# A six-layer decoder: the loop over the layers written out as straight code

## The edit

The loop over layers 1 to 5 is unrolled while the program is built, for all engines. The layer number is then a Python integer, so that every offset and semaphore count is a constant, and the layer body stands in each program five times. SyncE's separate last layer falls into the same loop: `next_weights` returns at once for it.

```diff
             def later(layer, before):
                 for g in range(NFB):
                     turns(Group(layer, before, g, "layer"))
                     if between and g == 2:
                         between(layer)
 
-            with nc.Fori(0, LAYERS - 2 if between else LAYERS - 1, engines=[eng.engine], hint_back_edge=True) as i:
+            for i in range(LAYERS - 1):
                 later(i + 1, i)
-            if between:
-                later(LAYERS - 1, LAYERS - 2)
             for g in range(2):
                 turns(Group(LAYERS, LAYERS - 1, g, "drain", blocks=False))
```

## What the kernel has to compute

```python
x = x + attn(layernorm(x)); x = x + xattn(layernorm(x), ctx, ctx)
def ffn_ref(x):                      # DEPTH = 6, HEADS = 16, DIM_HEAD = 64, WINDOW = 32
    for i in range(DEPTH):
        x = attn_layer(shift_tokens(x), Wqkv[i], q_scale[i], k_scale[i], Wo[i]) + x
        x = ffn_layer(shift_tokens(x), ln_g[i], ln_b[i], W1[i], b1[i], W2[i], b2[i]) + x
    return x
x = x + ffn_ref(layernorm(x))
# attn_layer: qkv = x @ Wqkv; l2norm, rotary; each window of 32 sees itself and the window before; @ Wo
# ffn_layer:  layernorm; hg = xn @ W1 + b1; (a * gelu(gate)) @ W2 + b2
```

## Where the time went without the edit

| | |
|---|---|
| median of 3 runs | 4078.18 us (4074.81 to 4085.17) |
| the profiled execution's own time | 4088.25 us |
| its span in the profile | 4086.4 us |
| mean granted clock of TensorE | 0.983 |
| TensorE busy | 3755.1 us, 92% of the span |
| ScalarE, VectorE, GpSimd busy | 79%, 77%, 63% |
| instructions in the profile | 141198 |
| instruction queues | 6.06 MB and 1.84 MB |
| chain that ended last | PE 56%, issue 14%, DVE 8%, ACT 7%, POOL 7% |

### Profiler output for the unedited kernel

One profiled execution on the slowest core, in us unless ns is written; L12 is line 12 of the kernel. 1 busy time (PEld: TensorE's weight loads), 2 busy tenths in 40 slices (PEclk: granted clock), 3 DMA queues, 4 the chain that ended last, 5 costly groups with the idle time before them and its releaser, 6 DMA issues.

```text
span 4086.4 us, 141198 instructions
## 1 busy us (share of the span) xinstructions
PE 3755.1 (92%) x51008; PEld 3043.0 (74%) x51008; DVE 3133.3 (77%) x4905; ACT 3230.8 (79%) x8954; POOL 2555.4 (63%) x3259
## 2 busy tenths in 40 slices
PE   5999699996899999999899999999989999899995
PEld 5888688885677777777777777777777777677774
DVE  6999544444788878888888887888888888888883
ACT  4888577774788888888788888888888888888883
POOL 3333332223777777777777777777777777777772
PEclk9999899998999999999999999999999999999998
DMA  2000000000121111211112111121111211111111
GB/s 84 0 0 0 5 0 0 0 0 21 25 53 39 38 33 44 55 36 39 32 42 55 35 36 37 39 58 33 38 40 37 54 38 36 42 32 39 39 34 43
DMA packets 128661, 134.17 MB, mean 33 GB/s; under 512 B 72001, under 2 KB 81474, under 8 KB 127170
## 3 DMA queue, kind: packets, MB, share of 16 engines
q1 hardware_dynamic: 128066, 126.27, 12.8%
HBM read 23.46 MB, written 2.10 MB: 6 GB/s over the span
## 4 chain that ended last, share of the span: by engine, by line
PE 56%; issue 14%; DVE 8%; ACT 7%; POOL 7%; SPq 4%; DMA 3%; ACTq 0%; DVEq 0%; POOLq 0%
PE bank L1403 6%; PE bank L1670 6%; PE bank L1654 5%; PE bank L1631 5%; PE bank L1405 5%; PE bank L1404 5%; PE bank L1681 4%; PE bank L1472 4%; PE bank L1450 3%; DVE tu L1214 3%; ACT P L916 2%; PE bank L1484 2%; SPq L461 2%; POOL rsb L594 2%; PE bank L1510 2%
## 5 line engine op out<-in xcount | busy, mean ns | idle before, releaser
L594 POOL TENSOR_TENSOR rsb<-tu 128x512 f32<-128x512 f32 x768 | 1009.8, 1318 | 191.2 <-DVE tu L1214 129.2
L1214 DVE TENSOR_TENSOR tu<-bank,tabs 128x1024 f32<-128x1024 f32 x768 | 917.9, 1220 | 170.4 <-ACT sq L880 63.5
L916 ACT ACTIVATE P<-bank,nb,rn 128x64 f32<-128x64 f32 x3072 | 959.9, 455 | 7.5 <-POOL nb L616 7.5
L556 POOL TENSOR_TENSOR P<-P,ri 128x512 f32<-128x512 f32 x256 | 266.1, 1039 | 590.1 <-DVE ri L1121 590.1
L1403 PE MATMUL bank<-W_high,yTh 128*128 128x512 f32 x1152 | 535.4, 465 | 57.5 <-DVE tu L1214 30.3
L632 POOL TENSOR_TENSOR P<-P,ri 128x1024 f32<-128x1024 f32 x192 | 367.4, 1913 | 296.7 <-DVE ri L1249 293.9
L1631 PE MATMUL bank<-ident,rsb 128*128 128x128 f32 x3072 | 455.4, 279 | 10.0 <-ACT KT L898 5.7
L1405 PE MATMUL bank<-W_high,yTl 128*128 128x512 f32 x1152 | 459.0, 398 | 5.8 <-issue 5.7
L1404 PE MATMUL bank<-W_low,yTh 128*128 128x512 f32 x1152 | 457.9, 397 | 0.0
L1631 PEld LDWEIGHTS bank<-ident,rsb 128*128 128x128 f32 x3072 | 350.4, 141 | 110.8 <-issue 54.9
L625 POOL TENSOR_TENSOR rsb<-rsb,rn 128x512 f32<-128x512 f32 x384 | 400.8, 1049 | 6.3 <-issue 2.4
(11 more groups left out here) (138 smaller groups left out, 8544.4 us busy)
## 6 DMA issues: line engine op xcount, KB each, us to landing
QP<-PTs SPq DMA_DIRECT2D x672, 64.0 KB, 2.0
V<-PTs SPq DMA_DIRECT2D x672, 64.0 KB, 2.0
W<-attn_w_dram SPq DMA_DIRECT2D x5, 1536.0 KB, 7.0
xs<-XB SPq DMA_DIRECT2D x48, 128.0 KB
xs<-XB SPq DMA_DIRECT2D x48, 127.0 KB
W<-attn_w_dram SPq DMA_DIRECT2D x5, 512.0 KB, 4.1
F<-up_w_dram SPq DMA_DIRECT2D x6, 384.0 KB, 7.4
XA<-x_dram SPq DMA_DIRECT2D x4, 512.0 KB, 6.1
```

Of the source, the lines that this page charges most:

```text
L594: pool.tensor_tensor(r, t[:, 0], t[:, 1, :, ::-1, :], ALU.add).then_inc(C.rsum.sem, 1)
L916: e = act.activation(pv[:, h], SPS[r][:, c * 2 * WIN:(c + 1) * 2 * WIN].rearrange("t (b k) -> t b k", b=2), ACT.Exp, bias=nb[:, r * 8 + c: ...
L1214: dve.tensor_tensor(t, ps, tb, ALU.mult).then_inc(C.rotated.sem, 1)
```

## Measured

Change in run time: +0.34%.

| | before | after |
|---|---|---|
| median | 4075.89 us (9 runs, 4069.93 to 4085.27) | 4091.50 us (9 runs, 4085.71 to 4095.19) |
| ratio | | 1.0034, 95% interval 1.0023 to 1.0045 |
| the profiled execution's own time | 4088.25 us | 4085.71 us |
| its span | 4086.4 us | 4083.9 us |
| instructions in the profile | 141198 | 135337 |

The kernel became slower by 0.34%; 4043 us had been predicted. So the traces serve to see what happens where, and the medians to say what it is worth.

What follows compares the result with a forecast made beforehand. The prediction took TensorE, busy over nine tenths of the time in the six layers, to carry the chain of waits. From 4078 us it took 15 for passages and 20 for groups, giving 4043 us, range 4008 to 4078.

Steps and rivals of the forecast that it cites:

- The first term: Passages between layers, last table load to next layer's first: straight code brings each down to layer 0's, saving 15 us.
- The yardstick: Passage after layer 0, where the loop is only entered: 63.8 us, the level straight code should bring every passage to.
- The second term: Groups within looped layers: 1.0 us more for each of 40 groups, half credited to removing register-computed counts and offsets, 20 us.
- The rival: Long straight program fetched less smoothly, VectorE or TensorE stopping 1 us in each of 40 groups: 4103 us; slower, chance 0.09.

## Review

### Why the prediction was wrong

The kernel went from 4075.89 to 4091.50 us, ratio 1.0034 (1.0023 to 1.0045), where 4043 us and a faster kernel had been forecast. Both terms of the forecast gain failed, and the cost that came in their place stood in the sum at nothing, because layer 0, straight already, was taken to show no such cost.

**The main cause: constants in TensorE's program.** Written straight, TensorE's program loses some 320 register instructions in each layer. With straight code on TensorE alone and loops on the other engines the kernel took 4092.67 us against 4081.43 (1.0031, 1.0018 to 1.0044), a loss as large as the whole. With five copies of TensorE's code that kept the register instructions it took 4068.90 us against 4076.21 (0.9978, 0.9966 to 0.9990). Both have the same loops on the other engines and layer code on TensorE that is never repeated. Between them lie 0.53% by the two ratios, 19 us by the medians, and these come with the constants: with the register instructions gone, 17 more separate semaphore instructions in each layer, and other placements of the code. Which of these it is was not separated. Against the placement alone speaks that five kernels with constants all through TensorE's program, with three sets of placements, came out at ratios of 1.0011 to 1.0037, all above that of the copies with registers, which were timed with one set and on another chip.

**What TensorE does there.** The scores of each of the 32 sequences in each layer are a burst of 128 small weight loads with 128 small matmuls, 256 instructions that go in 1.2 us when nothing stops them. Inside such bursts TensorE stops with all data there, and goes on 1.2 to 1.6 us after a 16 KB piece of code has landed: it waits for code. The time beyond 1.2 us, summed over 160 bursts, was 56.4 us in the trace with straight code on TensorE alone and 26.4 in that of the copies with registers. With constants, the next piece is asked for 0.8 us ahead of the last burst of each group of four sequences, and 3.5 us ahead with registers. Why the request comes later stays open, and so does how much of the 19 us goes this way: no run changed these stops and nothing else.

**The first term, 15 us for the passages, was a misreading.** The prediction took a wait of 5.3 us for a 128x32 VectorE instruction at a layer's start for the stall of VectorE's back edge. In the straight kernel the same instruction takes 5.64 us at 1488.63 us and ends 0.04 us after GpSimd's row of operations, which the splitting of the new weights makes long. It is a wait for GpSimd and did not go away: the four passages took 263.4 us in sum after, 266.5 before. The trace of the kernel before could have told it: the instruction ended at 1993.03 us and GpSimd's last weight split at 1992.99. In the first passage of before it took 0.25 us, and that had been taken for the missing back edge; why it was short there is open. The yardstick was also a low one: the 63.8 us of that first passage, where the loop is only entered, came out at 63.8 to 68.9 us in eleven traces, 68.0 in the straight kernel.

**The second term, 20 us for register work in the groups, had the wrong sign.** The prediction compared four groups of layer 0 (240.7 us) with four of layer 1 (244.9) and gave half of the difference to registers. Layer 1 without registers still took 243.2 us in the trace of after, against 241.9 in layer 0, and over layers 1 to 5 the four groups took 245.4 us on average after, 244.8 before. So no gain from the missing register work shows. TensorE's program with register instructions was the faster one. On the other four engines straight code was worth at most a little: with TensorE's loop put back, 0.9991 (0.9981 to 1.0001).

**The rival named the right place, but not the condition.** The prediction's way to a slower end was code fetched less smoothly, because it is never repeated: 4103 us. TensorE does wait for code, but the copies with live registers are never repeated either, and they were the fastest kernel of all. The argument against the rival, that layer 0, already straight, had the shorter groups, did not hold either: layer 0, whose counts are constants in both kernels, lost 0.33 us to such stops in each of its first 29 bursts before, where the looped layers lost 0.22.

**What was right:** executed instructions and loaded code did not grow (141198 to 135337 instructions; 370 to 361 pieces of 16 KB).

**The explanation that looked best and fell.** That the loop repeats a lucky placement of the boundaries between pieces of code was the first theory. With 128 semaphore increments put ahead of the layers in TensorE's looped program, which shift its code by half a piece, the time lost inside bursts went from 35.9 to 53.2 us, and the kernel's by nothing (1.0004, 0.9994 to 1.0014). Placement may matter to the straight code all the same: shifted by 128 instructions it was at 1.0011 (1.0001 to 1.0020), shifted by 256 at 1.0035 (1.0025 to 1.0046). The two were timed on different chips.

### What to carry to other kernels

Before a wait at a loop's turn is put down to the loop, look at what the other engines do at that moment, VectorE beside GpSimd above all: two instructions that end together point to the cause. Where an engine issues hundreds of tiny instructions in a row, its idle time named "issue" inside such a row is a price of its own, and it is to be looked at before the program's length or form is changed; unroll engine by engine and time each, since here copies of TensorE's code gained 0.22% with the register instructions kept and lost 0.31% to 0.37% without. When a visible stall grows or shrinks, compare end times: in the looped kernel 17 us more of stops inside bursts cost nothing.

### What the runs showed of the hardware that was not expected

- TensorE's code comes in pieces of 256 instructions. The stops in bursts lie at one place modulo 256 of the stream (71 of 71 in the straight kernel), last 1.0 us on average and up to 3.2 us, and end 1.2 to 1.6 us after the piece has landed; a piece takes about 1.1 us to come (1.05 us on average in the copies with live registers, 1.09 to 1.12 us in the other ten traces).
- How early the next piece is asked for goes with the instructions that stand in the stream: 0.8 us ahead of a group's last burst in code with constants, 3.5 us with register instructions, where the boundary lies 128 to 191 instructions into the burst.
- The turns of the loops cost little: copies with live registers on TensorE gained 7.3 us in the median over the looped program for four back edges and other boundaries together.
- A TENSOR_SCALAR of 128x32 on VectorE, 0.12 us at its shortest, took 5.6 us and 6.25 us while GpSimd worked without a pause. In the eleven traces it took over 5 us 31 times and ended each time 0.04 us after a GpSimd operation.
- The Trainium skill says in "Runtime: NRT & Kernel Launch", section "Instruction fetch mechanics", that a branch taken out of the current pages forces a fetch, and names this as a reason to unroll. The looped kernel with its prefetch hints was faster than straight code with constants (4075.89 against 4091.50 us), so the runs here don't bear out the advice for TensorE's program.
